# Two graph layers with experts: gate and experts in one block, results added in four groups, graph weights loaded earlier

**Trace summary.** The page is one execution under the profiler, slowest core; times in us unless marked ns, Lnnn a source line. Parts: engine busy times, 40 slices in busy tenths (PEclk is TensorE's granted clock), DMA queues, the critical chain, the costliest instruction groups (busy, mean ns, idle before and its releaser), DMA issues. The chain is left out here.

```text
span 1208.4 us, 16056 instructions
## 1 busy us (share of the span) xinstructions
PE 1053.0 (87%) x5393; PEld 758.0 (63%) x5393; DVE 599.3 (50%) x1557; ACT 269.4 (22%) x583; POOL 87.1 (7%) x126
## 2 busy tenths in 40 slices
PE   0899999999999809999999999619899989999948
PEld 0355558843444308999999999514577867666636
DVE  4997761035542355554555546293540033764564
ACT  0332221111000104332332333113101120422230
POOL 0000104000000001111111211100000000000000
PEclk9999999999999858999999999859999995999979
DMA  6000003000010144451424424382001000000012
GB/s 195 1 1 1 1 16 144 2 0 1 1 42 1 47 154 174 176 207 35 164 86 169 154 83 181 88 221 80 1 2 35 1 1 1 1 1 1 1 44 85
DMA packets 34977, 78.39 MB, mean 65 GB/s; under 512 B 4815, under 2 KB 5896, under 8 KB 34912
## 3 DMA queue, kind: packets, MB, share of 16 engines
q1 hardware_dynamic: 27921, 58.78, 14.4%
q0 software_dynamic: 4000, 13.11, 3.2%
q10 hardware_dynamic: 2991, 5.65, 1.8%
HBM read 66.11 MB, written 11.41 MB: 64 GB/s over the span
## 5 line engine op out<-in xcount | busy, mean ns | idle before, releaser
L1087 PEld LDWEIGHTS bank<-slot_c,w_sb 128*128 128x128 f32 x1536 | 177.9, 194 | 3.0 <-DVE slot_c L1133 1.2
L1087 PE MATMUL bank<-slot_c,w_sb 128*128 128x128 f32 x1536 | 178.3, 278 | 0.8 <-DVE slot_c L1133 0.8
L1117 ACT ACTIVATE hid<-bank,b_sb 128x128 f32<-128x128 f32 x192 | 70.4, 367 | 194.3 <-PE bank L1087 194.2
L1096 PE MATMUL bank<-w_hi,hid_hi 128*128 128x512 f32 x192 | 77.2, 402 | 0.0
L1096 PE MATMUL bank<-w_lo,hid_hi 128*128 128x512 f32 x192 | 75.1, 391 | 0.0
L1096 PE MATMUL bank<-w_hi,hid_lo 128*128 128x512 f32 x192 | 74.8, 390 | 0.0
L250 PE MATMUL bank<-w_kv,xn_c 128*125 128x512 f32 x160 | 73.0, 599 | 0.0
L1379 PE MATMUL bank<-xn_c,qi 128*128 128x250 f32 x320 | 69.4, 380 | 2.8 <-PEq L1284 2.8
L1144 DVE CAST hid_hi<-hid 128x128 fp32r<-128x128 f32 x192 | 46.0, 240 | 45.0 <-ACT hid L1117 43.1
L1379 PEld LDWEIGHTS bank<-xn_c,qi 128*128 128x128 f32 x320 | 61.6, 193 | 10.6 <-issue 3.2
L1152 DVE TENSOR_TENSOR y_sb<-bank,b_sb 128x512 f32<-128x512 f32 x24 | 16.6, 691 | 98.6 <-PE bank L1096 98.6
(11 more groups left out here) (316 smaller groups left out, 1722.3 us busy)
## 6 DMA issues: line engine op xcount, KB each, us to landing
w_sb<-in_L_ffn_w SPq DMA_DIRECT2D x16, 2048.0 KB
out_x<-x_res SPq DMA_DIRECT2D x10, 250.0 KB
x_res<-in_x ACTq DMA_DIRECT2D x2, 1120.0 KB
rows_d<-rows SPq DMA_DIRECT2D x2, 1120.0 KB
w_kv<-in_L_mix_w_qkv SPq DMA_DIRECT2D x1, 2048.0 KB, 8.0
b_sb<-in_L_ffn_b SPq DMA_DIRECT2D x8, 256.0 KB
qi<-in_L_mix_W_qkv SPq DMA_DIRECT2D x1, 2048.0 KB, 8.5
got<-rows_y SPq DMA_DIRECT2D x3, 448.0 KB
```

Source lines behind the costliest of these rows:

```text
L1087: ins = nc.tensor.matmul(hid_p[:, f % 4], w1_sb[:, q, b, f * P:(f + 1) * P], slot_c[:, b], start=b == 0, stop=b == KB - 1)
L1096: ins = nc.tensor.matmul(y_p, left[:, f], right[:, q, f], start=f == 0 and k == 0, stop=f == FB - 1 and k == 2)
L1117: nc.scalar.activation(hid[:, f], hid_p[:, f % 4], ACT.Gelu, bias=b1_sb[:, q, f:f + 1]).then_inc(s_gelu, 1)
```

**Timings so far.**

| | before |
|---|---|
| median of 3 runs | 1207.78 us (1207.74 to 1209.15) |
| profiled execution | 1210.23 us |
| span of its trace | 1208.4 us |
| busy PE | 1053.0 us (87%) |
| busy DVE | 599.3 us (50%) |
| busy ACT | 269.4 us (22%) |
| TensorE clock granted, mean | 0.936 of full speed |

**Task.**

```python
# layer 0, after graph aggregation and linear attention
scores = softmax(xf @ gate_w + gate_b)
top_w, top_i = top_k(scores, 2)
top_w = top_w / top_w.sum(-1)
for e in range(8):
    h = gelu(xf @ w1[e] + b1[e])
    out = out + combine[:, e:e+1] * (h @ w2[e] + b2[e])
x = x + out
# layer 1
xn = layernorm(x)
xw = xn @ W                                   # "graph weights" W: 512 x 512
msgs = (dinv[src] * dinv[dst])[:, None] * xw[src]
x = x + segment_sum(msgs, dst) + b + t_emb @ Wt + bt + mix(xn)
x = x + ffn(layernorm(x))
```

**Patch.** The gate's block and the experts' block become one, with each engine's experts list behind its gate list. `dinv` (the roots of the degrees) and the addition of the first group of results (tiles 0 and 1) move from the second layer's first block into it. The results are added and normalised in groups of 2, 3, 3 and 2 tiles, and the loads of the results are split at the same tiles, the first two tiles apart. `w_g` is loaded into the room of the last but one expert's w1 when that expert is done, under a semaphore of its own. The time weights and biases have another semaphore. `utmp` gets its own room, and the load of `w_out` waits for the ten products.

```diff
-RESULTS = ((0, 1), (1, 3), (3, 5), (5, 7), (7, 10))
+RESULTS = ((0, 1), (1, 2), (2, 5), (5, 8), (8, 10))
-LAST_NORMS = ((0, 5), (5, 8), (8, 10))
+NORMS = (((0, 5), (5, 10)),
+         ((0, 5), (5, 10)),
+         ((0, 2), (2, 5), (5, 8), (8, 10)),
+         ((0, 5), (5, 8), (8, 10)))
...
+            def add_results(dve, chain, c):
+                a, b = NORMS[2][c]
+                for i in range(a, b):
+                    for n in (2 * i, 2 * i + 1):
+                        dve.wait_ge(s_got[sum(i >= last for _, last in RESULTS)], 64)
+                        nc.vector.scalar_tensor_tensor(x_res[:, i], got[n % 2][:, i], choice[:, n % 2, i:i + 1], x_res[:, i],
+                                                       ALU.mult, ALU.add).then_inc(s_mix, 1)
+                        dve.wait_ge(s_mix, n + 1)
+                    ins = norm_stats(dve, 2, i)
+                chain(ins)
+                norm_variance(c, 2)
...
                     @block.sync
                     def _(sp):
                         load_expert(sp, 0)
                         tables["sp"] = read_table(sp)
+                        sp.wait_ge(s_ids, 2)
+                        load_expert(sp, 1)
...
+                        count, base = table[E0 - 2]
+                        sp.wait_ge(s_ye, base + count + 1)
+                        sp.sem_inc(s_passed, 1)
+                        sp.dma_start(w_g[:], blocks(t["L1_gnn_W"])).then_inc(s_wg, 16)
+                        load_results(sp, 0)
...
                     @block.vector
...
+                        nc.vector.tensor_scalar(rs_var[:], deg[:], 1.0, None, ALU.add).then_inc(s_dinv, 1)
+                        dve.wait_ge(s_dinv, 2)
+                        refine_rsqrt(chain, dinv[:], rs_var[:], rs_root[:], rs_tmp[:])
+                        add_results(dve, chain, 0)
...
                     @block.scalar
...
+                        act.wait_ge(s_rows, 64)
+                        act.wait_ge(s_ids, 2)
...
+                        act.wait_ge(s_dinv, 1)
+                        nc.scalar.activation(rs_root[:], rs_var[:], ACT.Sqrt).then_inc(s_dinv, 1)
+                        load_results(act, 1)
+                        norm_root(act, 2, 0)
...
-                with nc.Block() as block:
-                    @block.gpsimd
-                    def _(pool):
                         table = tables["pool"]
                         pool.sem_inc(s_sc, 1)
...
-                        for c in range(2):
...
+                        for c, low in enumerate(((0, 0), (0, 1), (1, 3), (3, 3))):
+                            if c > 0:
+                                add_results(dve, chain, c)
                             norm_apply(dve, chain, 2, c, xn_rows)
-                        dve.wait_ge(s_wg, 96)
+                            low_parts(*low)
+                        dve.wait_ge(s_small, 80)
...
-                        for i in range(HALF):
-                            norm_turn(pe, 2, i, xn_rows)
-                        pe.wait_ge(s_wg, 96)
-                        for i in range(LAG):
-                            xw_product(i)
-                        for i in range(HALF, NT):
-                            norm_turn(pe, 2, i, xn_rows)
-                            xw_product(i - HALF + LAG)
-                        for i in range(HALF + LAG, NT):
-                            xw_product(i)
+                        pe.wait_ge(s_wg, 16)
+                        for a, b in NORMS[2]:
+                            for i in range(a, b):
+                                norm_turn(pe, 2, i, xn_rows)
+                            for i in range(a, b):
+                                xw_product(i)
...
+                        order = ("columns 0 1", "scaled 0", "root 1", "columns 2 3 4", "scaled 1 2", "root 2", "scaled 3",
+                                 "columns 5 6 7", "root 3", "scaled 4 5 6", "columns 8 9", "scaled 7 8 9")
...
-                        sp.dma_start(w_g[:], blocks(t["L1_gnn_W"])).then_inc(s_wg, 16)
-                        sp.dma_start(w_t[:], blocks(t["L1_gnn_Wt"])).then_inc(s_wg, 16)
-                        sp.dma_start(t_emb[:], t["L1_gnn_t_emb"]).then_inc(s_wg, 16)
+                        sp.dma_start(w_t[:], blocks(t["L1_gnn_Wt"])).then_inc(s_small, 16)
+                        sp.dma_start(t_emb[:], t["L1_gnn_t_emb"]).then_inc(s_small, 16)
...
-                        sp.dma_start(w_out[:], blocks(t["L1_mix_W_out"])).then_inc(s_w1l, 16)
...
+                        sp.wait_ge(s_xw, NT)
+                        sp.dma_start(w_out[:], blocks(t["L1_mix_W_out"])).then_inc(s_w1l, 16)
```

More of the change, by code:

```diff
@@ L42 @@
 SUBS = SLOTS + 1
-RESULT_1 = 102 * 1024 + 256
-RESULTS = ((0, 1), (1, 3), (3, 5), (5, 7), (7, 10))
+RESULT_1 = 95 * 1024
+RESULTS = ((0, 1), (1, 2), (2, 5), (5, 8), (8, 10))
 E1 = 16
@@ L162, in norm_tiles @@
         def norm_tiles(which, c):
-            return slice(*LAST_NORMS[c]) if which == 3 else slice(c * HALF, (c + 1) * HALF)
+            return slice(*NORMS[which][c])
         def norm_variance(c, which=0):
@@ L170, in norm_root @@
             tiles = norm_tiles(which, c)
-            act.wait_ge(s_var, 2 * which + c + 1)
+            act.wait_ge(s_var, NORMS_BEFORE[which] + c + 1)
             nc.scalar.activation(rs_root[:, tiles], rs_var[:, tiles], ACT.Sqrt).then_inc(s_sqrt, 1)
@@ L175, in norm_apply @@
             norm_rstd(dve, chain, which, c)
-            for i in range(c * HALF, (c + 1) * HALF):
+            for i in range(*NORMS[which][c]):
                 norm_row(dve, which, i, rows)
@@ L180, in norm_rstd @@
             tiles = norm_tiles(which, c)
-            dve.wait_ge(s_sqrt, 2 * which + c + 1)
+            dve.wait_ge(s_sqrt, NORMS_BEFORE[which] + c + 1)
             refine_rsqrt(chain, rstd[:, tiles], rs_var[:, tiles], rs_root[:, tiles], rs_tmp[:, tiles])
@@ L865, in build, with results_total, load_results @@
                 s_lgs = sem("logit_columns_kept")
+                slot_c = place("slot_c", [P, KB, P], 34 * K)
+                hid = place("hid", [P, FB, P], 36 * K)
+                hid_hi, hid_lo = (place(n, [P, FB, P], (109 + 4 * i) * K, F32R) for i, n in enumerate(("hid_hi", "hid_lo")))
+                w2_hi = place("w2_hi", [P, 2, FB, D], 0, F32R)
+                w2_lo = place("w2_lo", [P, 2, FB, D], 72 * K, F32R)
+                s_hhi, s_hlo, s_whi, s_wlo = (sem(n) for n in ("hidden_high", "hidden_low", "w2_high", "w2_low"))
+                y_sb = place("y_sb", [P, D], 117 * K)
+                hid_p = bank[:, 4:8, 0:P]
+                turn_p = bank[:, 2, :].rearrange("p (b n) -> p b n", b=KB)
+                y_p = bank[:, 3, :]
+                def results_total(eng):
+                    return eng.value_load(table_i[0:1, 1, E0:E0 + 1], min_val=E0, max_val=SLOTS - 1)
+                def load_results(eng, c):
+                    total = results_total(eng)
+                    eng.wait_ge(s_sc, total + 1)
+                    eng.sem_inc(s_passed, 1)
+                    rows_c = rows_y[c * N:(c + 1) * N].rearrange("(t p) d -> p t d", p=TP)
+                    for n, (a, b) in enumerate(RESULTS):
+                        for rows in (slice(0, EVEN), slice(EVEN, TP)):
+                            eng.dma_start(got[c][rows, a:b], rows_c[rows, a:b]).then_inc(s_got[n], 16)
                 with nc.Block() as block:
@@ L871, in _ @@
                         tables["sp"] = read_table(sp)
+                        sp.wait_ge(s_ids, 2)
+                        load_expert(sp, 1)
+                        table = tables["sp"]
+                        for e in range(1, E0 - 1):
+                            count, base = table[e - 1]
+                            sp.wait_ge(s_ye, base + count + 1)
+                            sp.sem_inc(s_passed, 1)
+                            load_expert(sp, e + 1)
+                        count, base = table[E0 - 2]
+                        sp.wait_ge(s_ye, base + count + 1)
+                        sp.sem_inc(s_passed, 1)
+                        sp.dma_start(w_g[:], blocks(t["L1_gnn_W"])).then_inc(s_wg, 16)
+                        load_results(sp, 0)
                     @block.tensor
@@ L891, in _, with turn @@
                         tables["pe"] = read_table(pe)
+                        def turn(g):
+                            pe.wait_ge(s_xl, g * 16 + 16)
+                            for b in range(KB):
+                                ins = nc.tensor.transpose(turn_p[:, b], slot_r[:, b * P:(b + 1) * P], ident[:])
+                            ins.then_inc(s_xt, 1)
+                        turn(0)
+                        table = tables["pe"]
+                        pe.sem_inc(s_yd, 1)
+                        for e in range(E0):
+                            q = e % 2
+                            pe.wait_ge(s_w[e % 2], 64 * (e // 2 + 1))
+                            count, base = table[e]
+                            with pe.Fori(0, count) as i:
+                                g = base + i
```

(160 more changed lines are left out.)

26 lines of the change are left out of this document (11 added, 15 removed).

**Outcome.** The kernel now needs 1.5% less time.

| | before | after |
|---|---|---|
| median | 1207.84 us (4 runs, 1207.74 to 1209.15) | 1188.48 us (4 runs, 1186.69 to 1195.93) |
| ratio after / before | | 0.9849, 95% interval 0.9806 to 0.9892 |
| span of the trace | 1208.4 us | 1186.0 us |
| busy PE | 1053.0 us | 1050.1 us (89%) |
| busy DVE | 599.3 us | 600.2 us (51%) |

The kernel became 1.5% faster. The engines do the same work as before (busy times within 3 us), so the gain is waiting that went away. Lined up instruction by instruction, the two traces differ in three places.

What follows compares the result with a forecast made beforehand. The prediction took TensorE's waits on the other engines' order at the gate and after the last expert as the bound: 1 us off at the gate and 18 us at the results make 19 us, giving 1,188 us, between 1,182 and 1,196.

Steps and rivals of the forecast that it cites:

- At both places TensorE stands still and the others' order sets the time: At the gate and after the last expert, TensorE was said to idle while the other engines' order of work sets the time.
- The gate: only the block's end goes, 1 us: Between the gate's last VectorE result and the copy of the first slot's columns, dropping the block's end saves 1 us.
- the table's reading stays: At the gate, every engine still reads the table of experts after the change; no saving was forecast from it.
- The first product waited for the last bias load behind the results: After the last expert, the first graph-weight product started at 814.59 us, set by the last bias load queued behind the results.
- Results land from 783 on, the first product comes near 792: After the last expert, the first tile lands near 783 us, two are added by about 788, first product near 792.
- From there VectorE sets the pace: After the first product, VectorE's normalising sets the time: tiles 2 to 4 near 802, 5 to 7 near 812, last near 820.
- the forecast's own ends: At 3.5 us a product, TensorE ends tiles 5 to 7 near 826 us and the last two near 835.
- The way to a slower kernel, products at the 0.50 clock in small groups: Graph-weight products of 7 us would end near 861, the kernel taking about 1,215 us; chance of slower 0.03.
- The sum: 19 us, 1,188: Whole kernel: 18 us earlier after the last expert, 19 us with the gate, giving 1,188 us.
- the results' 18 us: After the last expert, the last graph-weight products end near 835 us instead of 852.95, 18 us earlier.

**Why the prediction was right, and where a step was off.**

**The main cause.** TensorE's ten products with the graph weights set the end of the second layer's start, and the first of them comes 22.6 us sooner: 13.7 us after the results' loads are issued (790.83 us in the trace), before 36.3 (814.59). The stage "results", from that issue to the last product, takes 57.3 us instead of 74.7, 17.4 us less. Two waits held the first product, one behind the other. The later one was for bias loads that shared a semaphore with the weights: with that semaphore parted and nothing else changed, the first product came at 805.0, the stage fell by 9.1 us, and the kernel took 1200.94 us against 1209.14. Behind it stood the rows, normalised five tiles at a time, and the weights, which landed at 805.0 too. With the weights loaded early but the results in two groups of five, the first product came at 804.84 us and the stage was 65.1 us; groups of 2, 3, 3 and 2 took the other 7.9 us. As the lists are written, they need the early load: with the weights loaded late again, the changed kernel waited for them until 802.3, its stage was 12.8 us longer, and it took 1205.44 us instead of 1188.48. Moving the degree roots and the first additions ahead of the block's end showed no gain beyond the stage's spread of 2 us when the groups were of five; with four groups, their part was not measured apart.

Point by point, each step of the prediction and what was measured:

- *At both places TensorE stands still and the others' order sets the time.* Right: before, it was idle from the last expert to 801.23 us and, after five turns of rows to columns, again until 814.59.
- *The gate: only the block's end goes, 1 us.* The mechanism was right, the term too small. The time to the first slot's columns fell by 1.4 us, and came back whole when gate and experts were put in two blocks again. The forecast that the table's reading stays was right: 16 register loads take VectorE 9.9 us. To the first product with w2 it is 2.35 us less than before; the other 1.0 us lies in the first slot's products, at a higher granted clock. Over the traces of all kernels, this time is 20.7 to 20.8 us in the three with gate and experts in one block and 22.4 to 23.0 in the four with two, so 1.6 to 2.4 us go with the merge.
- *The first product waited for the last bias load behind the results.* Right: with the biases under a semaphore of their own it came at 805.0 instead of 814.6.
- *Results land from 783 on, the first product comes near 792.* Right: the first addition came at 781.78, the first product at 790.83.
- *From there VectorE sets the pace.* This step failed. The times forecast for it were nearly exact (rows of tiles 2 to 4 ready near 802, measured 801.87; 5 to 7 near 812, measured 812.54; 8 and 9 near 820, measured 820.97), but the first of them has a wait in it that the forecast doesn't name: VectorE stood still for 2.31 us until 791.72, for the transfer with tiles 2 to 4. So there the number was partly luck. From the first product on TensorE waited for VectorE directly only once, 0.91 us until 801.01, and once by way of ScalarE: it waited 1.00 us until 815.20 for ScalarE's copies of turned columns, as ScalarE had itself been held until 813.24 by VectorE's work on earlier products. TensorE was still busy with tile 4 when the rows of 5 to 7 came, and with 5 to 7 until 826.12 when those of 8 and 9 came. After 801 TensorE itself is the limit, busy for 31.8 of 34.2 us, as the forecast's own ends (826 and 835, measured 826.12 and 834.34) imply: they were made of products of 3.5 us laid end to end.
- *The way to a slower kernel, products at the 0.50 clock in small groups.* It cost little: the first two products ran at a mean of 0.77 and took 9.28 us, where two later ones took 7.13; from 800 on the stretch shows 1.00. The gaps between the groups' products are 1.1 to 2.8 us, filled mostly with turns.
- *The sum: 19 us, 1,188.* Stages: 2.35 + 17.4 = 19.8 us. Medians: 19.4 us, 1188.48. The gate's term was too small by 1.4 us, and the results' 18 us was 0.6 too large, less than the 2 us by which that stage differs between two traces of the same code. That the median came within 1 us of the forecast is luck: the kernel's four runs reach from 1186.69 to 1195.93 us.

What the prediction didn't say is that the parts need each other: the parted semaphore alone is worth 9.1 of the stage's 17.4 us, the early load adds nothing visible to it while the groups are of five, and the four groups without the early load lose 4.5 us against it (70.1 us with them, 65.6 without).

**What to carry to other kernels.**

Look at what shares a semaphore with the transfer that a stage needs: parting it from loads that nobody needed yet brought the first product 8.3 us closer to the issue of the results' loads (28.0 us after it instead of 36.3) without moving any load. Then find what comes next, since waits stand behind each other: rows and weights both let go near 805, and it took moving both to reach 791. In fixed instruction lists a late input also stalls engines that don't use it: with the weights late and four groups, that one load held ScalarE's next root, and VectorE behind it for 13 us.

**What the runs showed of the hardware.**

The granted clock in untouched code differs from run to run, and moves the time by several microseconds. In the linear attention of layer 1, about 20 us after its first swap of sums, with the same instructions and the same inputs, the first line is the kernel after and the second the kernel with gate and experts in two blocks:

```profile
980.00:990.00 10.00, 10.00 (x29) 7.34 (x30) 2.84 (x4) 1.85 (x4) 0.00 (x0) 0.50 0.01 2
```

```profile
980.80:990.80 10.00, 10.00 (x53) 7.86 (x53) 5.68 (x8) 2.79 (x6) 0.00 (x0) 0.95 0.01 2
```

TensorE had been busy for 5.68 of the 10 us ahead in both. Then one kernel gets a mean of 0.95, near the 2.4 GHz level, and the other stays at 0.50 (1.2 GHz) for the 21.6 us to 1001.6, in which it is busy for 19.6. From the first swap of sums to the second it is 40.8 us in the kernel after and 33.0 in the other. The kernel before and the four other experiments have 40.8 as well, three of them with two blocks, so the number of blocks does not decide it. Elsewhere behind the results the other kernel lost 7.5 us again, so the two spans differ by only 1.2 us. Shifts of this size are larger than the gate's part of the change, which is why that part could be read only from its own stage. What decides between the two levels stays open.

A 1 MB load took 5.5 us from issue to landing while the experts ran, with only gathers and scatters of rows beside it, and 16.0 and 21.4 us when it was issued behind the loads of the results.
